# A new front for a token tower: table of roots, norms on turned rows, thresholds, regions cleared early

## The edit

- **First norm.** A row depends only on the position (128) and the embedding row (16), so its variance is one of 128x16 values. The two tables are centred, the 128x16 variances made by two small matmuls, and their inverse roots by one POOL power. Two matmuls per group then give the normalised rows already turned; what they multiply (`lookup_w`, `place_w`) holds the roots. For groups 1 to 3 POOL makes `place_w`; for group 0 DVE does. The statistics, the inverse roots, the normalising pieces and the transpose of that norm go.
- **Second norm.** ACT normalises as before, PE turns the result, and g2 and b2 are applied by ACT on the way out of PSUM, per partition. POOL's multiplication and DVE's addition go. h is kept turned (`h0T`).
- **Third norm.** q, k and v are projected from h0T with centred weights, and the thresholds are multiplied by the root of the variance instead: PE turns h0T back for the statistics, POOL makes a plain root (two instructions), PE spreads it (`spread_root`), ACT copies it out as the threshold (`thr`).
- **Attention** is computed turned. The router takes h1T and a centred Wr; its result is scaled in `choose`, which so waits for POOL's fourth inverse root. PE turns h1T for the statistics, and once more after the front for the residual sum.
- **Regions** are cleared whole (640 + 3 x 512 rows for each of 16 experts, 528 bytes a row) by four DMAs on SP's queue, the first ahead of the expert weights, the others between them; each group's scatters wait for its own. The 16 late `zero_fill` go. The ids and the six rows of scales go out on ACT's queue.
- `STAGES` has new numbers, so every engine's order is new.

```diff
+    EARLY = N + P
...
-        STAGES = dict(weights=(9.0, 9.1, 9.2, 9.3), x0=(6.0, 17.4, 32.6, 48.8), stats0=(8.3, 19.7, 34.9, 52.1), rsqrt0=(9.8, 21.2, 36.4, 53.6),
-                      ln0=(11.2, 23.2, 38.2, 55.3), xhatT=(13.0, 25.4, 40.9, 57.1), x1T=(13.7, 26.2, 41.7, 58.1),
...
+        STAGES = dict(W2=(13.3, 14.1, 15.4, 16.8),
+                      X=(14.1, 23.6, 32.7, 46.9),
...
+                      rsqrt3=(50.8, 66.8, 81.0, 93.7),
...
+                      rank=(56.3, 72.2, 86.5, 99.1),
...
+                      scatter0=(61.7, 74.5, 91.1, 106.1),
+                      scatter1=(59.2, 82.9, 95.5, 108.6),
+                      scatter2=(71.9, 77.1, 88.6, 101.0),
+                      scatter3=(64.3, 85.4, 98.1, 103.5),
+                      weights=(17.0,))
...
+            sp.wait_ge(zeros_ready, 1)
+            def clear(g, first, rows):
+                sp.dma_start(region_rows(first, rows),
+                             zero_rows[:, 0:rows // P, :].rearrange("p r c -> p (r c)").unsqueeze(1)
+                             .broadcast_to([P, EXPERTS, rows // P * ROW])).then_inc(zeros_out[g], 16)
+            clear(0, 0, EARLY)
             sp.dma_start(w1_sb[:], W1.rearrange("e d h -> d e h")).then_inc(w1_in, 16)
+            for g in range(1, GROUPS):
+                clear(g, EARLY + (g - 1) * N, N)
             sp.dma_start(w2_sb[:], W2.rearrange("e (c p) d -> p e c d", p=P)).then_inc(w2_in, 16)
...
-            sp.wait_ge(count_ready, 1)
-            for e in range(EXPERTS // 2):
-                zero_fill(sp, e)
...
+            pool.wait_ge(var_ready, 1)
+            pool.tensor_tensor(root_tab[:], var_tab[:], minus_half[:], ALU.pow).then_inc(root_ready, 1)
...
+            def place(g):
+                if g == 0:
+                    return
+                pool.wait_ge(root_tok_ready, 1)
+                pool.tensor_tensor(by_seq(place_w[:, g, :]), ident[:].unsqueeze(1).broadcast_to([P, GS, P]),
+                                   root_tok[:, g * GS:(g + 1) * GS].unsqueeze(2).broadcast_to([P, GS, P]),
+                                   ALU.mult).then_inc(place_ready, 1)
-            def scale_g2(g):
...
+            def plain_root(g):
+                at = norm_at(1, g)
+                pool.wait_ge(stats_ready[1], g + 1)
+                link(pool.tensor_scalar(var_eps[:, at, :], stats[:, at, :, 2], 1.0 / D, LN_EPS, ALU.mult, ALU.add))
+                pool.tensor_tensor(root[:, at, :], var_eps[:, at, :], plus_half[:], ALU.pow).then_inc(root_of[1], 1)
             def scatter_rows(s, g):
                 pool.wait_ge(staged, g + 1)
                 pool.wait_ge(slots_ready, g + 1)
+                pool.wait_ge(zeros_out[g], 16)
...
-            front(rsqrt0=scale_and_shift(0), rsqrt1=scale_and_shift(1), rsqrt2=scale_and_shift(2),
-                  rsqrt3=scale_and_shift(3), scale=scale_g2, **scatter_of)
+            front(W2=place, rsqrt1=inverse_root(0), root2=plain_root, rsqrt3=inverse_root(2), **scatter_of)
...
+            act.dma_start(ids_i[:], x).then_inc(ids_in, 16)
+            for i, row in enumerate((g1, b1, g2, b2, conv_b[0:D], conv_b[D:2 * D])):
+                act.dma_start(rows6[i:i + 1, :], row.rearrange("(o n) -> o n", o=1)).then_inc(rows_in, 16)
...
+            def evacuate_h0T(g):
+                act.wait_ge(zhatT_psum, g + 1)
+                act.activation(h0T[:, g, :], bank[3][:], ACT.Identity, scale=cols6[:, 2:3],
+                               bias=cols6[:, 3:4]).then_inc(h0T_ready, 1)
+            def evacuate_thr(g):
+                act.wait_ge(bc_psum, g + 1)
+                act.activation(thr[:, g, :], bank[0][:], ACT.Copy, scale=Q_THRESH).then_inc(thr_ready, 1)
...
-            for e in range(EXPERTS // 2, EXPERTS):
-                zero_fill(act, e)
+            front(weights=weights, x1T=evacuate_x1T, tanh=gate_tanh, a=gate_a, ln1=norm_z, h0T=evacuate_h0T,
+                  thr=evacuate_thr, ln3=norm_h1, copy=copy_rows)
...
+            link(dve.memset(zero_rows[:], 0.0))
+            dve.memset(zero_rows[:, :, ROW_PLACE:ROW_PLACE + 1].bitcast(I32), NOWHERE).then_inc(zeros_ready, 1)
+            dve.wait_ge(emb_in, 32)
+            link(dve.bn_stats(tab_stats[:].rearrange("p t c -> p (t c)"), tab[:].rearrange("p t d -> p d t")))
+            dve.tensor_tensor(tabc[:], tab[:], tab_stats[:, :, 1:2].broadcast_to([P, 2, D]),
+                              ALU.subtract).then_inc(tab_centred, 1)
...
+            dve.wait_ge(var_psum, 1)
+            dve.tensor_scalar(var_tab[:], bank[3][:, 0:ROWS_EMB], pos_var[:], LN_EPS, ALU.add,
+                              ALU.max).then_inc(var_ready, 1)
+            dve.wait_ge(root_ready, 1)
+            dve.tensor_copy(root_rows[:], root_tab[:].unsqueeze(1).broadcast_to([P, P // ROWS_EMB, ROWS_EMB])
+                            ).then_inc(root_rows_ready, 1)
+            link(dve.tensor_tensor(found_root[:], found[:], root_tab[:].unsqueeze(1).broadcast_to(every_id), ALU.mult))
+            dve.tensor_reduce(root_tok[:], found_root[:], AX_X, ALU.add).then_inc(root_tok_ready, 1)
...
+            dve.scalar_tensor_tensor(out=by_seq(lookup_w[:]), in0=by_seq(bank[2][:]), scalar=part_row[:],
+                                     in1=root_rep[:].unsqueeze(1).broadcast_to([P, GS, L]), op0=ALU.is_equal,
+                                     op1=ALU.mult).then_inc(lookup_ready, 1)
...
             def spikes_qk(g):
+                dve.wait_ge(thr_ready, g + 1)
                 dve.wait_ge(qk_psum, 2 * g + 1)
-                dve.tensor_scalar(spike_q[:, g, :], bank[4][:], Q_THRESH, None, ALU.is_ge)
+                dve.tensor_tensor(spike_q[:, g, :], bank[4][:], thr[:, g, :], ALU.is_ge)
...
             def make_h1(g):
-                dve.tensor_tensor(h1[:, g, :], bank[4][:], h0[:, g, :], ALU.add).then_inc(h1_ready, 1)
+                dve.tensor_tensor(h1T[:, g, :], bank[5][:], h0T[:, g, :], ALU.add).then_inc(h1T_ready, 1)
...
             def choose(g):
                 dve.wait_ge(logits_psum, g + 1)
+                dve.wait_ge(root_of[2], g + 1)
+                link(dve.tensor_tensor(scaled[:, seqs, :], fresh,
+                                       root[:, norm_at(2, g), :].unsqueeze(2).broadcast_to([P, GS, EXPERTS]), ALU.mult))
...
             for g in range(GROUPS):
-                last = dve.tensor_tensor(by_seq(h0[:, g, :]), by_seq(h1[:, g, :]), stage[:, 0, g, :, 0:D], ALU.add)
+                dve.wait_ge(h1_again, g + 1)
+                dve.tensor_tensor(by_seq(base[:, g, :]), by_seq(bank[g][:]), stage[:, 0, g, :, 0:D],
+                                  ALU.add).then_inc(base_sum, 1)
...
+            def lookup(g):
+                if g == 0:
+                    pe.wait_ge(lookup_ready, 1)
                 else:
+                    pe.wait_ge(a_ready, g)
+                rows = slice(g * (P // GROUPS), g * (P // GROUPS) + ROWS_EMB)
+                pe.matmul(bank[2][:], tabc[rows, 0, :], lookup_w[rows, :], start=True, stop=False)
+                pe.matmul(bank[2][:], tabc[:, 1, :], place_w[:, g, :], start=False, stop=True).then_inc(x_psum, 1)
...
+            def spread_root(g):
+                pe.wait_ge(root_of[1], g + 1)
                 for s in range(GS):
+                    last = pe.matmul(blocks(bank[0], s), root[:, norm_at(1, g), s:s + 1].broadcast_to([P, P]), ident[:],
+                                     start=True, stop=True)
+                last.then_inc(bc_psum, 1)
...
-                    last = pe.matmul(blocks(bank[4], s), blocks(routed[:, g, :], s), blocks(spike_v[:, g, :], s),
+                    last = pe.matmul(blocks(bank[5], s), blocks(spike_v[:, g, :], s), blocks(routed[:, g, :], s),
...
+            front(weights=weights, X=lookup, convg=conv_gate, conva=conv_a, z=turn_z, zhT=turn_zhat, h0=turn_h0,
+                  bc=spread_root, qk=project, v=project_v, score=score, attn=attend, h1=turn_h1, logits=router, rank=rank)
+            for g in range(GROUPS):
+                turn(bank[g], h1T[:, g, :]).then_inc(h1_again, 1)
...
+            pe.wait_ge(base_sum, GROUPS)
```

More of the change, by code:

```diff
@@ L465, in norm_x0, with normalise @@
-            def norm_x0(g):
-                normalise(g, 0, [blocks(bank[0], s) for s in range(GS)], parts_of(work["xhat"], g))
+                    act.wait_ge(wrc_psum, 1)
+                    act.activation(wrc_sb[:], bank[7][:, 0:EXPERTS], ACT.Copy).then_inc(wrc_ready, 1)
+            def normalise(g, which, src, dst, signal):
+                act.wait_ge(root_of[which], g + 1)
+                at = norm_at(which, g)
+                for s in range(GS):
+                    act.activation(dst[s], src[s], ACT.Identity, scale=root[:, at, s:s + 1],
+                                   bias=shift[:, at, s:s + 1]).then_inc(signal, 1)
@@ L497, in copy_rows @@
             def copy_rows(g):
[L498 removed]
+                act.wait_ge(xf_ready, GS * (g + 1))
                 act.activation(stage[:, 1, g, :, 0:D], stage[:, 0, g, :, 0:D], ACT.Copy).then_inc(staged, 1)
```

(40 more changed lines are left out.)

433 lines of the change are left out of this document (226 added, 207 removed).

## What the kernel has to compute

```
x  = layer_norm(emb[ids] + pos) * g1 + b1
y  = conv(x, 3 taps, 256 outputs) + conv_b ;  glu = a * sigmoid(gate)
h  = layer_norm(glu + x) * g2 + b2
xa = layernorm(h) ; q, k = xa Wq', xa Wk' >= 0.25 ; v = xa Wv' >= 0.3
h  = h + ((causal q k') > 0.1) v
xf = layernorm(h) ; the best 2 of 16 experts by softmax(xf Wr + br)
out = h + xf + sum of the two: weight * (gelu(xf W1[e] + b1[e]) W2[e] + b2[e])
```

## Where the time went without the edit

| | |
|---|---|
| median of 3 runs | 217.27 us (215.65 to 217.74) |
| profiled execution | 217.3 us, of which the span of its instructions is 215.6 us |
| busy, share of the span | PE 67%, POOL 56%, DVE 40%, ACT 40% |
| front, up to the end of the last scatter to `slots` | 0 to 127.05 us |
| expert loop on PE | 130.6 to 188.1 us |
| last result scatters, gather, output | 188.1 to 215.6 us |

### Profiler output for the unedited kernel

One profiled execution on the slowest core, in us unless ns is written; L12 is line 12 of the kernel. 1 busy time (PEld: TensorE's weight loads), 2 busy tenths in 40 slices (PEclk: granted clock), 3 DMA queues, 4 the chain that ended last, 5 costly groups with the idle time before them and its releaser, 6 DMA issues.

```text
span 215.6 us, 3293 instructions
## 1 busy us (share of the span) xinstructions
PE 145.4 (67%) x769; PEld 100.1 (46%) x769; DVE 87.0 (40%) x280; ACT 85.7 (40%) x252; POOL 119.7 (56%) x183
## 2 busy tenths in 40 slices
PE   3949679899878860198061865999999999930000
PEld 1623344554454350054040424987877899930000
DVE  2400222545756585118218932364333322310174
ACT  2041242654574612260040032565666678720330
POOL 6200335353653588877676740577777777776150
PEclk9999958889999696557855595799999999995555
DMA  1799300000000010011112632333434432000666
GB/s 41 220 370 370 140 0 2 0 3 2 0 0 2 0 50 28 25 38 50 38 38 68 178 95 66 85 109 110 114 102 123 114 80 68 18 18 13 184 206 195
DMA packets 23179, 18.11 MB, mean 84 GB/s; under 512 B 3249, under 2 KB 20971, under 8 KB 23032
## 3 DMA queue, kind: packets, MB, share of 16 engines
q1 hardware_dynamic: 19448, 13.08, 20.7%
q0 software_dynamic: 2560, 4.27, 5.8%
q10 hardware_dynamic: 1152, 0.54, 0.9%
HBM read 11.42 MB, written 7.51 MB: 88 GB/s over the span
## 4 chain that ended last, share of the span: by engine, by line
PE 53%; POOL 16%; issue 9%; DVE 7%; DMA 6%; ACT 4%; SPq 1%; DVEq 0%; POOLq 0%; ACTq 0%
PE bank L983 13%; PE bank L845 12%; PE bank L973 10%; POOL slots L413 7%; POOL rs_work L247 3%; POOL parts L428 3%; PE bank L960 3%; DMA work_a<-parts 3%; PE bank L814 2%; PE bank L912 2%; PE bank L825 2%; PE bank L784 2%; DVE work_c L770 2%; PE bank L875 2%; ACT work_b L459 1%
## 5 line engine op out<-in xcount | busy, mean ns | idle before, releaser
L428 POOL DMA_INDIRECT parts<-work_a,xt x48 | 47.3, 985 | 24.2 <-DVE work_a L753 16.6
L413 POOL DMA_INDIRECT slots<-stage,slot_of x32 | 32.6, 1020 | 11.8 <-issue 10.0
L531 ACT ACTIVATE act_hT<-bank,tile_b 128x128 f32<-128x128 f32 x96 | 30.0, 363 | 19.9 <-PE bank L973 19.9
L983 PE MATMUL bank<-w_sb,act_hT 128*128 (+1 forms) x192 | 32.5, 293 | 1.4 <-issue 0.4
L983 PEld LDWEIGHTS bank<-w_sb,act_hT 128*128 128x128 f32 x192 | 25.7, 195 | 7.3 <-issue 6.9
L753 DVE TENSOR_TENSOR work_a<-bank,fb_bc 128x128 f32<-128x128 f32 x48 | 14.0, 292 | 35.5 <-PE bank L983 35.0
L845 PE MATMUL bank<-x1T,convw_sb 128*128 128x512 f32 x48 | 26.5, 707 | 1.8 <-ACT x1T L470 1.8
L245 POOL TENSOR_SCALAR rs_work<-stats 128x4 f32<-128x4 f32 x16 | 3.7, 231 | 36.8 <-DVE stats L579 36.3
L973 PE MATMUL bank<-xtT,tile_w 128*128 128x128 f32 x128 | 21.0, 290 | 0.3 <-issue 0.3
L973 PEld LDWEIGHTS bank<-xtT,tile_w 128*128 128x128 f32 x128 | 18.2, 205 | 0.5 <-issue 0.5
L247 POOL TENSOR_TENSOR rs_work<-rs_work,minus_half 128x4 f32<-128x4 f32 x16 | 16.6, 1038 | 1.3
(11 more groups left out here) (141 smaller groups left out, 221.9 us busy)
## 6 DMA issues: line engine op xcount, KB each, us to landing
xt<-slots SPq DMA_DIRECT2D x48, 66.0 KB, 1.9
w_sb<-in_L_ffn_W_dram SPq DMA_DIRECT2D x1, 2048.0 KB, 9.0
fb_bc<-in_L_ffn_b_dram SPq DMA_DIRECT2D x1, 1024.0 KB, 5.3
work_b<-parts SPq DMA_DIRECT2D x4, 256.0 KB, 3.5
work_a<-parts SPq DMA_DIRECT2D x4, 256.0 KB, 5.7
out_dram<-work_c SPq DMA_DIRECT2D x4, 256.0 KB, 2.2
parts<-work_a,xt POOLq DMA_INDIRECT x48, 2.3
slots<-zero_rows SPq DMA_DIRECT2D x9, 66.0 KB, 5.1
```

What stands on the lines that cost most here:

```text
L413: pool.indirect_dma_start(out=slots, out_offset=bass.IndirectOffsetOnAxis(ap=slot_of[:, g, k, s:s + 1].bitcast(U32), axis=0), in_=stage[:, ...
L428: pool.indirect_dma_start(out=parts, out_offset=bass.IndirectOffsetOnAxis(ap=xt[:, u, ROW_PLACE:ROW_PLACE + 1].bitcast(U32), axis=0), in_= ...
L531: last = act.activation(act_hT[:, b, c, :], bank[2 + b][:, c * P:(c + 1) * P], ACT.Gelu, bias=tile_b1[:, c, j:j + 1])
L983: last = pe.matmul(bank[5 + j % 2][:, 0:D], act_hT[:, b, c, :], flat(w2_sb[:, expert_of(j), c, :]), start=(c == 0), stop=(c == 1))
```

## A guess before measuring

The front was taken to end with POOL's gapless scatter stretch, which hangs on when it starts. First scatter 10.4 us earlier, stretch 54.1 instead of 53.2: 217.3 - 10.4 + (54.1 - 53.2) = 207.8 us, range 203 to 214.

## On the chip

Change in run time: -5.9%.

The changed kernel took **203.54 us** (median of 4 runs, 202.75 to 204.18) where the kernel before took 216.46 beside it: a ratio of 0.941, 95% interval 0.932 to 0.949. The forecast was 207.8 with a range of 203 to 214. In a later set the two stood at 203.47 and 215.66, ratio 0.947 (0.942 to 0.951), so the gain is 11 to 13 us. A ratio is taken from fast runs alone (within 1.5% of the kernel's fastest) and a median from all, so the two can differ by half a per cent and more. The profiled execution took 204.18, its span 202.4.

What follows compares the result with a forecast made beforehand.

Steps and rivals of the forecast that it cites:

- a cheap power: Rival: POOL's power over 16 columns costs what 4 do, everything after it 2.5 us earlier, 205.3; 12 in 100.
- Part 1: Table path up to the first conv matmul on PE: starts at 20.5 instead of 14.76, later by 5.7 us.
- Part 2: PE from first conv to rank of group 0: 41.0 instead of 53.7 us; first scatter at 63.5, 10.4 earlier.
- Part 3: POOL's scatter stretch: 54.1 us with 0.7 of stall, ending at 117.6 instead of 127.05.
- Part 4: PE behind the last rank: turns and filler end about 121, just covered by first expert rows at 121.2; clears cost nothing.
- The gain at the first expert tiles: Start of the expert loop: if the clock is up there, first tiles may win 1 us; not counted.
- The clock did not drop: Rival: the lost clock of slices 5 to 8, some 5 us of PE work, returns in Part 2; 212.8; 15 in 100.
- POOL did not starve: Rival: the stall in POOL's stretch is 2 us in each of three groups; 213.1; 7 in 100.
- this rival: Slow clears at 155 GB/s on SP's queue delay the biases, experts start 35 us late; 253; 6 in 100.

Runs made afterwards that it cites:

- power_twice: The changed kernel with POOL's power over the 128x16 table run twice, the first lookup starting 2.9 us later; 206.14 us.
- the long filler: The changed kernel with 7, 18 and 8 filler matmuls of 512 columns where PE waits before the first lookup; 201.34 us.
- conv_back: The changed kernel with both conv halves of group 3 again ahead of rank of group 0 on PE; 208.56 us.
- split2: The changed kernel with fillers at the start and ahead of the experts, place matmul before lookup, and POOL's small sums and products before each power on DVE; 197.69 us.
- clear_twice: The changed kernel with the clears of groups 1 to 3 issued twice, first into a spare tensor, 13 MB more on SP's queue; 207.0 us.
- old_clear_early: The kernel before with the early clears alone, the sixteen late fills gone; 215.16 us, ratio 0.9996.
- short filler: The changed kernel with 6, 8 and 3 filler matmuls of 512 columns where PE waits before the first lookup; 202.98 us.

## Afterwards

### Why the prediction was right, and where it was off

Direction and mechanism held: the end follows the start of POOL's scatter stretch, and that start was set by PE's order and length ahead of it. The predicted steps against the profile of after:

| step | predicted | measured | difference |
|---|---|---|---|
| first conv matmul | 20.5 | 19.70 | -0.8 |
| from there to rank of group 0 | 41.0 | 37.8 | -3.2 |
| rank to first scatter | 2.0 | 2.85 | +0.85 |
| POOL's stretch | 54.1 | 53.2 | -0.9 |
| end of last scatter to the end | 90.2 | 90.6 | +0.4 |

They add up to the 3.6 between 207.8 and the 204.18 of the profiled execution. The median, 203.54, lies half a us above the lower end of the range, so the range held only just. It had left room below for a cheap power, shorter waits and a full clock at the experts, not for a sum of PE's work that was too long; that it held is in part luck.

**Part 1** had one unknown, the power over 128x16: taken as 3.55, measured 2.94. From 4 to 16 columns it costs 1.90 more, 0.16 per column and not 0.21, so part of the 1.04 is fixed. The start was right otherwise, and power_twice shows that its whole size counts. The GPSIMD Engine Reference of the Trainium skill (3.1, Elementwise) gives about 2.6 cycles per element, measured with an add of two tensors; an estimate from that figure for those twelve columns would be 0.03 us. The 1.90 shows that it does not carry over to a power.

**Part 2** is the mis-sized term. Half clock: the first conv pair took 6.65 against 5.42 for the next, so 1.2 and not 2.7; it varies (6.04 to 7.27 over the traces, 5.39 with the long filler), and 2.7 lies beyond the longest of them (7.27, 1.85 over the next pair). Waits: 0.78, 0.43 and 0.78, 2.0 instead of 2.4. The work came to 34.6 instead of 35.9: in a timeline the last matmuls of one group overlap the next group's first, so that a turn of 0.60 takes up 0.44 when logits follow; I summed the durations where the distance between starts was wanted. That made the sum 1.9 too long; the lookups, at 1.0 per matmul and not 0.9, gave 0.6 of it back. The conv halves behind rank were priced right (5.3, conv_back 5.1). Rank to first scatter I had too short by 0.85: from the end of `slot` on DVE (59.46) to the scatter 0.92 pass, which I had not counted. It is no work of POOL's, since in conv_back, where POOL had been idle for 5.37, the same 0.92 pass (64.55 to 65.47).

**Part 3** was right: no wait of POOL for row numbers over 0.3. The 0.7 of stall did not come, though split2 shows how near it was.

**Part 4** erred in one place, without cost. I had the filler end at 121, just covered; it ended at 111.3. I took the four turns of h1T at half clock, 6.5; they took 3.37 at a mean clock of 0.56, for the 1.63 that I read as half clock was a turn at the pace of ACT's four pieces ahead of it (1.65). I took the filler at 6.67 (5.35), and, worked back, PE's last rank at about 106.7, where it came at 99.72. The gain at the first expert tiles that I left out did not come either: PE idled 5.67 and the clock was 0.50 again.

**The rivals.** The power was not cheap. The clock did not drop before rank of group 0 (it does from 77 us on, where PE waits for POOL; POOL's gaps of 0.3 show no loss by it in this trace). POOL did not starve. The clears ran at up to 388 GB/s, far above the 202 at which I saw a loss begin. That bound went with a need at 123; with the 109 of clear_twice it is 228, an estimate (23.7 MB from 5.5 on). With half as many bytes again on the queue the loss came by just that path, the biases. The price of this rival was added up wrong: 35 us on 207.8 are 243, not 253.

What I did not see: the sum started from an execution of before whose half clock had cost it some 3 us more than that of old_clear_early; against a median of 215.7 it lies 1.6 high. The steps were absolute times built up from 0, so the forecast of the time did not suffer; the forecast of the gain, 9.5, was held against a run at the high end. Of the 13.5 us in the two profiles, 5.1 are the moved conv halves, by conv_back; 2 to 3 look like the clock of that execution, and the other 5 to 6 like shorter work and waits on PE. No run separates these, nor one rewritten norm from another.

### What to carry to other kernels

Find the engine whose work runs without a gap up to the end of a stage, and ask what starts it: three runs here, at three places, moved the end by 0.8 to 1.0 of what they added ahead of that start or inside the stretch, and 18 MB of transfers beside it moved nothing; 13 MB more did, by the one load that PE waits for. A start can be pulled forward only until the next limit, here the row numbers of group 1. When such a start is a chain of matmuls, count distances between starts, not durations, and price a half clock at both levels: its length varies from run to run. Filler matmuls paid here where no wait stood behind them and not where one of 2.1 or 2.66 us did, and they cost what they run over.

### What the runs showed of the hardware that I had not expected

- The granted clock reads 1.00 in the first 20 us of the changed kernel although the lookups take 2.07 us there, and the same ones 1.12 at 27 us and behind the long filler. Ahead of the first change that it records, the row can't be trusted in these traces; the durations can.
- An early rise of the clock was lost again: behind 2.1 us of waiting, after short filler, the lookups were back at 2.07.
- POOL's power takes 1.04 for 4 columns and 2.94 for 16; a line through the two, an estimate, is about 0.4 us and 0.16 per column.
- A scatter's time on POOL does not depend on the queue it competes with (993 ns beside one that is full up to 109 us, 1011 in the changed kernel), its landing does: 5.9 and 6.7 us beside a full queue, 2.3 beside an empty one.
- Clears from SBUF ran at 385 GB/s, the expert weights behind them at 313, both at a DMA share of 1.05.
